# A four-layer cross-attention stack: row norms made later and for several groups a call, operand buffers cleared by ScalarE, x loaded in eight pieces, and one layer without its norm stage

### What does this kernel compute?

```python
# x: (32, 128, 128); ctx_1024: (32, 128, 128)
def many_heads(q, k, v, ...):                       # L0 and L2
    qh, kh, vh = proj(q, Wq, bq), proj(k, Wk, bk), proj(v, Wv, bv)   # (b, 16, t, 8)
    scores = einsum('bhqd,bhkd->bhqk', qh, kh) / sqrt(8)
    out = einsum('bhqk,bhkd->bhqd', softmax(scores), vh)
    return concat(out) @ Wo.T + bo

def mixture(x, ...):                                # L0
    logits = l2norm(xf) @ l2norm(gate_w).T
    top_scores, top_idx = top_k(sigmoid(logits), 8)
    combine = sum(one_hot(top_idx) * normalised(top_scores))
    routed = sum_e combine[:, e] * ((silu(xf @ w_gate[e]) * (xf @ w_up[e])) @ w_down[e])
    return routed + (silu(xf @ sw_gate) * (xf @ sw_up)) @ sw_down

x = x + tanh(g_xattn[0]) * many_heads(layernorm(x), ctx, ctx, ...)
x = x + tanh(g_ffn[0])   * mixture(layernorm(x), ...)
x = x + tanh(g_xattn[1]) * single_head(layernorm(x), ctx, ...)
x = x + tanh(g_ffn[1])   * quantised_mlp(layernorm(x), ...)
x = x + tanh(g_xattn[2]) * many_heads(layernorm(x), ctx, ctx, ...)
x = x + tanh(g_ffn[2])   * channel_mix(layernorm(x), ...)
x = x + tanh(g_xattn[3]) * single_head_3(layernorm(x), ctx, ...)
x = x + tanh(g_ffn[3])   * spectral_map(layernorm(x), ...)
```

### What does the change do?

- `RowNorm.invert` and `invert_rows` take a range of groups and work on all their columns in one call. The mixture's calls leave the pipeline's step for each group's output and are made at steps 31 to 40 and after the last (`NORM_AT`).
- ScalarE clears buffers 1 and 2 of `parts_t` in layer 0 and all three in layer 2, with a Copy activation scaled by zero. Each buffer has a semaphore of its own.
- x is loaded in eight pieces, one a group, six of them between the reads of `sync`. Steps 4 and 5 of TensorE, VectorE and GpSimd, which project and cut the second group, come right behind steps 1 and 2.
- GpSimd's normalisation of a group is parted over two steps.
- Layer 2's attention has a `RowNorm` on the statistics that the block before it left, instead of the norm stage. A block that clears released semaphores is added behind the first two blocks.

```diff
-    def invert(self, pool, n):
-
-        rows = slice(GB * n, GB * n + GB)
+    def invert(self, pool, first, end):
+
+        rows, s = slice(GB * first, GB * end), 5 * self.inverts
         var, ev, r, f, y = self.mv[:, rows, 1], self.eps_var[:, rows], self.rstd[:, rows], self.fix[:, rows], self.rough[:, rows]
-        half = self.halves[:, 0:GB]
-        pool.wait_ge(self.mv_ready, n + 1)
+        self.inverts += 1
+        pool.wait_ge(self.mv_ready, end)
         pool.tensor_scalar(ev, var, LN_EPS, None, ALU.add).then_inc(self.step, 1)
-        pool.wait_ge(self.step, 5 * n + 1)
-        pool.tensor_tensor(y, ev, half, ALU.pow).then_inc(self.step, 1)
-        pool.wait_ge(self.step, 5 * n + 2)
+        pool.wait_ge(self.step, s + 1)
+        pool.tensor_tensor(y, ev, self.halves[:, rows], ALU.pow).then_inc(self.step, 1)
...
+        pool.tensor_tensor(r, y, f, ALU.mult).then_inc(self.ready, end - first)
+
+    def invert_rows(self, pool, first, end):
+
+        rows, k = slice(GB * first, GB * end), 7 * self.row_inverts
         var, s, r, f, y = self.mv[:, rows, 1], self.square[:, rows], self.rstd[:, rows], self.fix[:, rows], self.rough[:, rows]
-        half = self.halves[:, 0:GB]
-        pool.wait_ge(self.ready, n + 1)
+        self.row_inverts += 1
+        pool.wait_ge(self.ready, end)
...
-    def normalise(self, eng, n):
+    def normalise(self, eng, n, part=slice(0, GB)):
         reach(eng, self.xt_made, n - 1)
-        if self.norm.ready is not None:
-            eng.wait_ge(self.norm.ready, n + 1)
-        for j in range(GB):
+        eng.wait_ge(self.norm.ready, n + 1)
+        for j in range(GB)[part]:
             b = GB * n + j
             last = eng.tensor_scalar(self.xn[n % 2][:, j], self.x[:, b, :], self.norm.mean(b), self.norm.scale(b),
                                      ALU.subtract, ALU.mult)
-        last.then_inc(self.xn_ready, 1)
-
-    def clear_parts(self, eng, i):
-        eng.memset(self.parts_t[i][:].bitcast(F32), 0.0).then_inc(self.parts_clear, 1)
+        if part.stop == GB:
+            last.then_inc(self.xn_ready, 1)
+
+    def clear_parts(self, pool, i):
+        pool.memset(self.parts_t[i][:].bitcast(F32), 0.0).then_inc(self.parts_clear[i], 1)
+
+    def clear_parts_scalar(self, act, i):
+        flat = self.parts_t[i][:].rearrange("p s r t -> p (s r t)").bitcast(F32)
+        act.activation(flat, self.g["ident"][:, 0:1].to_broadcast([128, 2 * self.PAIRS * GT // 2]), ACT.Copy,
+                       scale=0.0).then_inc(self.parts_clear[i], 1)
...
         if n is not None and 2 <= n + 1 < GROUPS:
-            self.normalise(pool, n + 1)
-        n = self.group(s, 2, self.Y_LAG)
-        if n is not None and self.after is not None:
-            self.after.invert(pool, n)
-            if self.after.with_inverse:
-                self.after.invert_rows(pool, n)
+            self.normalise(pool, n + 1, slice(0, 2))
+        n = self.group(s, 0)
+        if n is not None and n >= 2:
+            self.normalise(pool, n, slice(2, GB))
...
-                def rows(i):
-                    sp.dma_start(x[:, 8 * i:8 * i + 8], x_rows[:, 8 * i:8 * i + 8]).then_inc(x_loaded[i], 16)
+                def rows(n):
+                    sp.dma_start(x[:, GB * n:GB * n + GB], x_rows[:, GB * n:GB * n + GB]).then_inc(x_loaded[n], 16)
+
+                def more_rows(n):
+                    for i in ((2, 3), (4, 5, 6, 7))[n] if n < 2 else ():
+                        rows(i)
 
                 a0.context(sp, 0)
                 rows(0)
+                rows(1)
                 a0.context(sp, 1)
-                rows(1)
                 sp.dma_start(gr[:], gate_in).then_inc(gate_loaded, 16)
                 sp.dma_start(sd[HID:2 * HID], down_in).then_inc(gate_loaded, 16)
-                rows(2)
-                rows(3)
-                a0.sync(sp)
+                a0.sync(sp, more_rows)
...
-                for s in range(a0.STEPS):
+                a0.scalar(act, 0)
+                a0.clear_parts_scalar(act, 1)
+                a0.scalar(act, 1)
+                a0.clear_parts_scalar(act, 2)
+                for s in range(2, a0.STEPS):
                     a0.scalar(act, s)
-                    if s in (6, 10, 14):
-                        load(act, 2 + (s - 6) // 4)
+                    if s in (7, 11, 15):
+                        load(act, 2 + (s - 7) // 4)
...
+                a0.clear_parts(pool, 0)
                 pool.memset(g["ones_bf"][:], 1.0).then_inc(ones_made, 1)
                 a0.clear_maxima(pool)
                 pool.wait_ge(w_loaded[0], 16)
                 pool.tensor_copy(g["ident_bf"][:], w["ident"]).then_inc(ident_made, 1)
-                a0.clear_parts(pool, 0)
                 pool.wait_ge(halves_made, 1)
                 a0.gpsimd(pool, 1)
-                norm_a.invert(pool, 0)
+                norm_a.invert(pool, 0, 2)
                 a0.gpsimd(pool, 2)
-                norm_a.invert(pool, 1)
-                a0.clear_parts(pool, 1)
+                a0.gpsimd(pool, 5)
+                a0.gpsimd(pool, 6)
                 pool.wait_ge(w_loaded[1], 16)
                 pool.tensor_copy(pick[:], w["pick"].unsqueeze(2).to_broadcast([128, 8, 128])).then_inc(pick_made, 1)
+                norm_a.invert(pool, 2, 4)
+                a0.clear_values(pool)
+                a0.gpsimd(pool, 7)
                 gate_norms()
-                a0.clear_values(pool)
-                for s in range(3, a0.STEPS):
+                for s in range(8, a0.STEPS):
                     a0.gpsimd(pool, s)
-                    if s == 3:
-                        a0.clear_parts(pool, 2)
-                    if 3 <= s < 3 + GROUPS - 2:
-                        norm_a.invert(pool, s - 1)
+                    if s == 11:
+                        norm_a.invert(pool, 4, 8)
+                    if s in NORM_AT:
+                        if NORM_AT[s][0] == "rows":
+                            norm_m.invert_rows(pool, *NORM_AT[s][1:])
+                        else:
+                            norm_m.invert(pool, *NORM_AT[s][1:])
+                norm_m.invert(pool, 7, 8)
+                norm_m.invert_rows(pool, 5, 8)
...
+                def loaded_stats(n):
+                    dve.wait_ge(x_loaded[n], 16)
+                    norm_a.row_stats(dve, n)
+
                 a0.vector(dve, 0)
-                dve.wait_ge(x_loaded[0], 16)
-                norm_a.row_stats(dve, 0)
+                loaded_stats(0)
+                loaded_stats(1)
                 bias_cuts()
                 a0.normalise(dve, 0)
-                norm_a.row_stats(dve, 1)
                 a0.vector(dve, 1)
                 a0.normalise(dve, 1)
+                a0.vector(dve, 4)
+                loaded_stats(2)
+                a0.vector(dve, 5)
+                loaded_stats(3)
                 dve.wait_ge(bias_rows, 1)
                 dve.tensor_copy(biases[:], ps_r).then_inc(biases_made, 1)
                 dve.wait_ge(gate_loaded, 32)
                 dve.tensor_tensor(gsq[:], gr[:], gr[:], ALU.mult).then_inc(gate_step, 1)
                 dve.wait_ge(gate_step, 1)
                 dve.tensor_reduce(gn[:, 0:1], gsq[:], AX.X, ALU.add).then_inc(gate_step, 1)
-                for s in range(2, a0.STEPS):
+                for s in range(6, a0.STEPS):
                     a0.vector(dve, s)
-                    if 2 <= s < GROUPS:
-                        dve.wait_ge(x_loaded[s // 2], 16)
-                        norm_a.row_stats(dve, s)
-                    if s == 5:
+                    if 4 <= s - 3 < GROUPS:
+                        loaded_stats(s - 3)
...
-                a0.tensor(pe, 1)
+                for s in (1, 4, 5):
+                    a0.tensor(pe, s)
                 pe.wait_ge(ident_made, 1)
                 pe.wait_ge(bias_step, 8)
                 for i in range(5):
                     last = pe.matmul(ps_r[:, i], cut[:, i], g["ident_bf"][:], start=True, stop=True)
                 last.then_inc(bias_rows, 1)
-                for s in range(2, a0.STEPS):
-                    if s == 7:
-                        pe.wait_ge(gate_step, 9)
-                        pe.transpose(ps_gate[:, 0:E], gr[:], w["ident"][0:E, 0:E]).then_inc(gate_turned, 1)
+                for s in range(6, a0.STEPS):
                     if s == 8:
                         pe.wait_ge(biases_made, 1)
                         pe.wait_ge(pick_made, 1)
-                    if s == 9:
-                        pe.wait_ge(gate_made, 1)
                     if s == 14:
                         pe.wait_ge(ones_made, 1)
                         pe.wait_ge(tg_made, 1)
+                    if s == 18:
+                        pe.wait_ge(gate_step, 9)
+                        pe.wait_ge(a0.q_rest, 5)
+                        pe.transpose(ps_gate[:, 0:E], gr[:], w["ident"][0:E, 0:E]).then_inc(gate_turned, 1)
+                    if s == 19:
+                        pe.wait_ge(gate_made, 1)
...
```

(122 more changed lines are left out.)

12 lines of the change are left out of this document (6 added, 6 removed).

### What does the profiler show before the change?

One profiled execution on the slowest core, in us unless ns is written; L12 is line 12 of the kernel. 1 busy time (PEld: TensorE's weight loads), 2 busy tenths in 40 slices (PEclk: granted clock), 3 DMA queues, 4 the chain that ended last, 5 costly groups with the idle time before them and its releaser, 6 DMA issues. The chain is left out here.

```text
span 974.2 us, 21046 instructions
## 1 busy us (share of the span) xinstructions
PE 743.7 (76%) x7951; PEld 510.8 (52%) x7952; DVE 626.9 (64%) x1437; ACT 419.3 (43%) x755; POOL 284.3 (29%) x661
## 2 busy tenths in 40 slices
PE   3359888877899999997993353336999995758978
PEld 1136555555566666665772212203767773536855
DVE  2737666655566666654777575855877874894763
ACT  1036555545322222223551295113777664635621
POOL 4885666643200000000000003846656520210000
PEclk9999999989999999997996555556999998888975
DMA  6237533310534334321100000034444410001102
GB/s 191 68 128 230 157 110 110 99 35 2 130 83 97 84 85 91 90 47 33 44 12 0 1 0 1 0 113 141 159 147 132 143 41 2 1 8 48 33 12 75
DMA packets 67712, 72.69 MB, mean 75 GB/s; under 512 B 4944, under 2 KB 54816, under 8 KB 67360
## 3 DMA queue, kind: packets, MB, share of 16 engines
q1 hardware_dynamic: 66896, 67.43, 24.2%
q10 hardware_dynamic: 720, 3.95, 1.2%
HBM read 56.42 MB, written 14.94 MB: 73 GB/s over the span
## 5 line engine op out<-in xcount | busy, mean ns | idle before, releaser
L334 DVE TENSOR_REDUCE a_rowmax<-ps_s 128x8 f32<-128x1024 f32 x64 | 78.1, 1220 | 65.0 <-PE ps_s L440 64.0
L334 DVE TENSOR_REDUCE a_rowmax<-a_ps_s 128x8 f32<-128x1024 f32 x64 | 78.2, 1222 | 21.1 <-PE a_ps_s L440 19.6
L734 ACT ACTIVATE m_silu<-ps_s 128x512 f32<-128x512 f32 x64 | 38.2, 597 | 119.3 <-PE ps_e L772 118.9
L1383 POOL PARTITION_ALL_REDUCE m_peak<-m_in_localmax x1 | 0.4, 377 | 295.3 <-issue 295.3
L380 ACT ACTIVATE a_probs<-ps_e 128x1024 f32<-128x1024 f32 x64 | 65.5, 1024 | 37.6 <-PE ps_e L458 35.0
L691 DVE TENSOR_TENSOR m_prod<-m_silu,ps_e 128x512 f32<-128x512 f32 x64 | 43.8, 685 | 58.8 <-ACT m_silu L734 58.8
L380 ACT ACTIVATE a_probs<-a_ps_e 128x1024 f32<-128x1024 f32 x64 | 65.6, 1025 | 25.6 <-PE a_ps_e L458 22.1
L771 PE MATMUL ps_s<-m_xs,wp 128*128 128x512 f32 x128 | 67.1, 606 | 0.0
L772 PE MATMUL ps_e<-m_xs,wp 128*128 128x512 f32 x128 | 65.8, 596 | 0.0
L696 DVE TENSOR_TENSOR m_hid<-m_prod,a_parts_t 128x512 f32<-128x512 f32 x64 | 44.3, 692 | 7.0
L468 PE MATMUL ps_o<-a_probs,a_v_aug 128*32 128x128 f32 x1024 | 44.3, 295 | 0.0
(11 more groups left out here) (400 smaller groups left out, 1955.6 us busy)
## 6 DMA issues: line engine op xcount, KB each, us to landing
a_parts_t<-scratch SPq DMA_DIRECT2D x192, 128.0 KB, 2.9
a_parts_t<-combine SPq DMA_DIRECT2D x16, 768.0 KB, 10.1
scratch<-a_k_parts SPq DMA_DIRECT2D x16, 384.0 KB, 2.4
scratch<-a_q_parts SPq DMA_DIRECT2D x16, 384.0 KB, 3.2
a_ctx_b<-ctx_t SPq DMA_DIRECT2D x16, 256.0 KB, 3.2
a_parts_t<-combine SPq DMA_DIRECT2D x16, 256.0 KB, 3.9
a_cs<-ctx_t SPq DMA_DIRECT2D x16, 256.0 KB, 2.7
x<-x_in SPq DMA_DIRECT2D x4, 512.0 KB, 6.0
```

What stands on the lines that cost most here:

```text
L334: dve.tensor_reduce(self.rowmax[n % self.BUFS][:, :, 4 * half:4 * half + 4], self.ps_s, AX.X, ALU.max).then_inc(self.max_ready, 1)
L734: act.activation(self.silu[k % 2][:], self.ps_g[k % 2], ACT.Silu).then_inc(self.silu_ready, 1)
```

### What were the times without the change?

| | before |
|---|---|
| median of 3 runs | 979.01 us (974.36 to 980.65) |
| the profiled execution: time, span | 976.68 us, 974.2 us |
| busy in the span: PE, DVE, ACT, POOL | 743.7, 626.9, 419.3, 284.3 us |
| mean granted TensorE clock | 0.873 |
| layer 0's attention: first score matmul | 37.78 us |
| layer 0's attention: first negated maxima | 54.79 us |
| layer 2's attention: first and last score matmul | 662.6, 803.6 us |
| GpSimd's two norm calls for one group of the mixture | 119.23 to 124.83 us |
| norm stage of layer 2's attention, on VectorE | 628.34 to 634.41 us |

### What was expected?

TensorE and its feeding chain, including a wait on GpSimd, were taken to bound the first layer's attention. Sum: 979 - 31 - 11 - 8 + 1.5 = 930 us; predicted 932 us, range 917 to 951.

### Did it help?

The edit saved 4.8% of the run time.

The kernel after the change takes 930.63 us (median of 4 runs, 928.46 to 932.44), the kernel before 976.76 us (median of 4, 974.36 to 980.65): ratio 0.9523, 95% interval 0.948 to 0.9566, so 46 us faster. The forecast was 932 us, its sum 930 us; that sum started from 979 us, the median of the three runs known then.

What follows compares the result with a forecast made beforehand.

Steps and rivals of the forecast that it cites:

- The middle: Layer 0's attention: GpSimd's row norms delay the maxima TensorE transposes; about 5.9 us a group, 35 us, less 4 returned: -31 us.
- The start: Layer 0's attention: with clears on ScalarE and q, k cut earlier, the first negation moves from 54.79 to near 43 us: -11 us.
- The third layer (layer 2): Its attention: key matmul no longer waits for a context load behind the norm stage, no normalising beside GpSimd's clears: -8 us.
- The added block: The new block that clears semaphores: adds about 1.5 us.
- The feared lower clock: Denser stretch granted 0.75, not 0.93: 210 us of TensorE work becomes 260, kernel 985 us; slower by over 1%: 0.03.

### Why was the prediction right?

**The main cause.** The kernel became 46 us faster mainly because, in layer 0's attention, GpSimd no longer waits in its own queue for row statistics that VectorE makes in the same step, with the mixture's two norm calls and the negated maxima of the next batch queued behind that wait. Put back alone, the mixture's norm calls cost 32 us (962.8 us); moved late alone in the kernel before, they bring 31 us (945.9 us). With both calls together just one step later, behind the maxima and with their statistics there, the kernel takes 935.9 us, and TensorE's waits on the maxima are 1.6 us, where they are 21.9 us with the calls put back.

**The middle, forecast -31 us, measured -30.8 us.** The forecast took the idle share of the stretch and the lower clock together, 24.2 us a group down to 18.3 us, times six groups, less 4 us. The whole is right; the make-up is not quite. It took all idle time of the groups as gone (4.1 us a group, 25 us); 20.6 us went. The clock was put at 1.8 us a group, 11 us; it gave 10.2 us. The groups gained 4.0, 4.0, 5.4, 5.2, 6.4, 5.4 and 0.5 us, so it was below 5.9 us in most, and the 4 us expected to be given back by the calls at steps 31 to 40 are not seen: the groups there are the shortest, 17.0 and 18.0 us. The two misses cancel, which is luck. The forecast also named only the work ("first makes both row norms") as what delays the maxima. The wait ahead of that work was needed as well: with the same 83.9 us of GpSimd work, but placed behind the statistics, the stretch takes 127.5 us. In the kernel before, the maxima lay ready 7.9 us, 2.35 us of them in the wait and 5.55 us in the calls, for a stall of TensorE of 3.88 us.

**The start, forecast -11 us, measured -13.1 us at the first negation and -15.3 us at the first write of x.** The forecast had the maxima ready at 43.8 us and negated from 54.8 us, since GpSimd was clearing and inverting. That is right in the main, but the last clear ended at 41.1 us; what GpSimd did with the maxima ready was to make roots and cut keys and queries, which the clears had pushed back. With the two clears that ScalarE took over put back on GpSimd, the first negation came 5.6 us later and the kernel took 936.8 us, so they are 5.6 us of the gain. The rest was not taken apart.

**The third layer (layer 2), forecast -8 us, measured -2.1 us.** This is the term that was mis-sized. It rested on the key matmul, which waited for a context load issued only behind the norm stage, and on normalising beside GpSimd's clears. Dropping the norm stage won 6.6 us at the key matmul, and 9.1 us at the first scores, from 662.6 - 626.6 = 36.0 to 607.5 - 580.6 = 26.9 us behind the start of the last statistics of layer 1. The forecast stopped there. It left out that the norm work had to go somewhere: a sixteen-column root, 4.6 us with its steps, and the clearing of the value buffers, 4.7 us, now stand on GpSimd ahead of the first two batches' maxima, when TensorE is only starting and runs at the lower clock. From first scores to first write of x the layer takes 46.6 us for 39.6 us: 4.2 us of this is TensorE at a granted clock of 0.75 in place of 0.87, 2.8 us is TensorE standing longer. With the root moved behind step 12, 4.5 of these 7.0 us come back; with the value buffers cleared earlier too, this piece takes 38.8 us.

**The added block, forecast +1.5 us.** From the last write of x in layer 0's attention to the last statistics of layer 1, mixture and block included, the two kernels differ by 0.1 us. The block itself shows in the traces: from the start of the mixture's last statistics to the first operation of the norm stage behind it, it takes 1.5 us (399.5 to 401.0) where it took 0.6 us (446.1 to 446.7). So the block costs 0.9 us, and the rest of that stretch gave 0.8 us back.

**The feared lower clock did not come where it was feared.** The forecast's way to end slower was that the denser stretch is granted less clock, 0.75 for 0.93, two figures that stand in none of its rows (they have 0.91 and 1.00). The denser stretch was granted more, 1.00 for 0.92. The clock did fall to 0.75 in another place, the start of layer 2's attention, where TensorE stands longer than before, and that cost 4.2 us; with the root and the clears out of the way there it was 0.86.

**How near the sum came is partly luck.** The terms add up to -48.5 us, and the two spans differ by 48.2 us, because the miss in the third layer (5.9 us too much expected) was met by the start (4.3 us too little expected) and by the stretch with the added block (put 1.4 us too dear). The medians differ by 46.1 us only; but the sum also started from 979 us, 2.2 us above the median that the kernel before has over four runs. So 930 meets 930.6 by errors that cancel; the 31 us of the middle are what was forecast for its reason.

### What carries over to other kernels?

A call on an in-order queue costs its wait and its work to all that stands behind it: in a software pipeline put a side calculation at least one step behind the step that makes its input, even if its length stays the same. Look at what is queued behind each wait, above all behind waits for the same step of another engine. When a stage is removed, follow the work that it held to its new place and read the first mark at which work flows again, not the first one that moves.

### What did the hardware show beyond that?

A gap of TensorE costs more than its own length. In the kernel before, the eight score matmuls of a half batch took 0.40 us ahead of the gap of 3.88 us and 0.64 us behind it, until 0.39 us came back 3 us later; the timeline of the kernel before shows all four:

```profile
120.30 0.40 PE L440 MATMUL ps_s<-a_parts_t 64*128 64x128 bf16 x8
126.24 0.23 PE L478 MATMUL ps_n<-ident_bf,a_negmax 128*128 128x128 bf16 x1 [3.88 <-POOL a_negmax L313]
127.22 0.64 PE L440 MATMUL ps_s<-a_parts_t 64*128 64x128 bf16 x8
130.18 0.39 PE L440 MATMUL ps_s<-a_parts_t 64*128 64x128 bf16 x8
```

That is the step between the two levels of the clock, 2.4 and 1.2 GHz: the granted clock is 1.00 from 120 to 122.3 us, 0.50 from 127.2 to 129 us and 1.00 again from 130 us. Over the stretch it made 10.2 of the 30.8 us.

VectorE is held up by GpSimd's clears. In the kernel before, VectorE's four normalisations beside GpSimd's clears in layer 2 took 10.83 us; the same four alone took 1.11 us, and in the kernel after, with the clears on ScalarE, eight took 3.40 us. The first line below is a small operation of the norm stage that starts beside a clear of 3.51 us and lasts 3.52 us; with no clear beside it the same operation takes 0.17 us in layer 1. The first three lines are of before, the last is of after:

```profile
628.95 3.52 DVE L1560 TENSOR_SCALAR mean<-mean 128x32 f32<-128x32 f32 x1
...
634.74 1.11 DVE L238 TENSOR_SCALAR a_xn<-x,mean,rstd 128x128 f32<-128x128 f32 x4 [0.33 <-PEq L1551]
...
647.21 10.83 DVE L238 TENSOR_SCALAR a_xn<-x,mean,rstd 128x128 f32<-128x128 f32 x4
```

```profile
589.14 3.40 DVE L243 TENSOR_SCALAR a_xn<-x,a_n_mv,a_n_rstd 128x128 f32<-128x128 f32 x8
```

The Trainium skill, page SBUF — State Buffer, section Who interferes with whom, says that a VectorE instruction in a two-port mode, which `tensor_scalar` can enter, contends with GpSimd, and that the one that issues first has the shared ports for the whole instruction while the other is blocked. These traces agree on VectorE's side, by the 3.52 us beside a clear of 3.51 us. In the 10.83 us one VectorE instruction lasted 9.95 us, over four GpSimd instructions and not one. Which mode these ran in no row shows.

GpSimd's power operation grows with the columns: 1.04 us for 4, 1.67 us for 8, 2.37 us for 12 and 2.93 us for 16. One of sixteen columns thus saves 1.2 us against four of four, and the small steps around them, but ahead of a critical batch it is one long piece. ScalarE clears a buffer of 128x4096 f32 in 3.60 us, GpSimd in 3.51 us.
